# Gated cross-attention and top-2 experts on one core: statistics in a later slot, sums kept in the output array

**Trace summary.** The page is one execution under the profiler, slowest core; times in us unless marked ns, Lnnn a source line. Parts: engine busy times, 40 slices in busy tenths (PEclk is TensorE's granted clock), DMA queues, the critical chain, the costliest instruction groups (busy, mean ns, idle before and its releaser), DMA issues. The chain is left out here.

```text
span 2198.7 us, 29442 instructions
## 1 busy us (share of the span) xinstructions
PE 2071.1 (94%) x10526; PEld 1753.1 (80%) x10526; DVE 1461.1 (66%) x2118; ACT 1097.2 (50%) x1993; POOL 812.5 (37%) x562
## 2 busy tenths in 40 slices
PE   8899999998999999999999999999999996749995
PEld 6788888887888888878888888888888884737774
DVE  5676677776766777867667777677666665773331
ACT  4455555554555555645555556555555553423332
POOL 1333333453333333523333334333333332154553
PEclk9999999999999999999999999999999998559998
DMA  4565555445565555456655554454444442734666
GB/s 138 135 144 125 124 121 124 116 115 145 126 143 122 122 120 120 105 131 163 144 125 125 125 120 116 110 147 112 112 114 113 113 94 91 239 106 90 107 107 142
DMA packets 248720, 274.33 MB, mean 125 GB/s; under 512 B 100728, under 2 KB 182648, under 8 KB 248512
## 3 DMA queue, kind: packets, MB, share of 16 engines
q1 hardware_dynamic: 238544, 247.64, 45.8%
q0 software_dynamic: 9888, 24.81, 5.9%
q10 hardware_dynamic: 144, 0.00, 0.0%
HBM read 118.40 MB, written 26.02 MB: 66 GB/s over the span
## 5 line engine op out<-in xcount | busy, mean ns | idle before, releaser
L410 POOL TENSOR_TENSOR pT_lo<-moved,pT_hi 128x512 fp32r<-128x512 f32 x252 | 326.5, 1307 | 651.5 <-ACT pT_hi L445 612.1
L481 ACT ACTIVATE probs<-ps_scores,neg_max 128x1024 f32<-128x1024 f32 x252 | 281.4, 1117 | 143.3 <-DVE neg_max L569 115.1
L569 DVE TENSOR_REDUCE neg_max<-ps_scores 128x1 f32<-128x1024 f32 x256 | 313.3, 1224 | 35.2 <-PE ps_scores L23 24.3
L576 DVE STREAM_TRANSPOSE blocks<-probs 128x1024 f32<-128x1024 f32 x252 | 311.4, 1236 | 0.0
L21 PE MATMUL ps_proj<-wvp_hi,ctxT_hi 128*128 128x256 f32 x1024 | 291.6, 285 | 13.4 <-DVE kT_second_lo L544 8.4
L445 ACT ACTIVATE pT_hi<-moved 128x512 fp32r<-128x512 f32 x504 | 276.9, 625 | 40.3 <-DMA moved<-blocks 35.7
L22 PE MATMUL ps_proj<-wvp_lo,ctxT_hi 128*128 128x256 f32 x1024 | 290.8, 284 | 0.0
L23 PE MATMUL ps_proj<-wvp_hi,ctxT_lo 128*128 128x256 f32 x1024 | 290.7, 284 | 0.0
L544 DVE TENSOR_TENSOR v_lo<-ps_proj,v_hi 128x256 fp32r<-128x256 f32 x256 | 106.1, 415 | 175.7 <-ACT v_hi L445 174.8
L21 PEld LDWEIGHTS ps_proj<-wvp_hi,ctxT_hi 128*128 128x128 f32 x1024 | 196.7, 192 | 24.7 <-DVE kT_second_lo L544 8.2
L21 PE MATMUL ps_proj<-ctxT_hi,wqk_hi 128*128 128x512 f32 x512 | 202.5, 396 | 1.9 <-DVE ctxT_lo L544 1.9
(11 more groups left out here) (220 smaller groups left out, 4403.0 us busy)
## 6 DMA issues: line engine op xcount, KB each, us to landing
moved<-blocks SPq DMA_DIRECT2D x1008, 128.0 KB, 2.4
wqk_raw<-in_L_xattn_Wk_dram SPq DMA_DIRECT2D x64, 256.0 KB, 3.4
wqk_raw<-in_L_xattn_Wq_dram SPq DMA_DIRECT2D x64, 256.0 KB, 3.2
wv_raw<-in_L_xattn_Wv_dram SPq DMA_DIRECT2D x32, 512.0 KB, 5.1
wo_raw<-in_L_xattn_Wo_dram SPq DMA_DIRECT2D x64, 256.0 KB, 2.6
w_raw<-_ffn_expert_gate_up_dram SPq DMA_DIRECT2D x32, 256.0 KB, 3.8
stage<-in_ctx_dram SPq DMA_DIRECT2D x96, 64.0 KB, 2.5
stage<-in_x_dram SPq DMA_DIRECT2D x4, 1024.0 KB, 6.2
```

The source lines that it names most:

```text
L410: nc.gpsimd.tensor_tensor(out, whole, high.bitcast(F32), ALU.subtract).then_inc(ready, 1)
L481: nc.scalar.activation(probs[:, i % 2] if n < N - 1 else last_probs[:, i], ps_scores[i % 2][:], ACT.Exp, bias=neg_max[:, ring, i:i + 1], a ...
L569: nc.vector.tensor_reduce(neg_max[:, ring, i:i + 1], ps_scores[i % 2][:], AX_X, ALU.max, negate=True).then_inc(max_ready, 1)
L576: nc.vector.transpose(blocks[:, :, i].rearrange("p c k j -> p k c j"), probs[:, i % 2].rearrange("p (k c j) -> p k c j", c=NB, j=BLK)).the ...
```

**Timings so far.**

| what | value |
|---|---|
| median of 3 runs | 2203.88 us (2199.91 to 2203.98) |
| profiled execution | 2200.57 us, span 2198.7 us |
| PE busy | 2071.1 us (94%) |
| DVE busy | 1461.1 us (66%) |
| ACT busy | 1097.2 us (50%) |
| POOL busy | 812.5 us (37%) |
| PE in 1984 to 2180 us (expert tiles) | 191.41 of 196 us, clock 1.00 |

**Reference program.**

```python
x = x + tanh(g_xattn[0]) * xattn(layernorm(x), ctx, Wq, Wk, Wv, Wo)     # x (4, 512, 512), ctx (4, 1024, 512), 16 heads of 128
x = x + tanh(g_ffn[0]) * ffn(layernorm(x), router, gate_up, down)       # 8 experts, top 2, inner width 256

def xattn(xn, ctx, ...):
    q = (xn @ Wq).reshape(b, sq, H, HD) / sqrt(HD); k = (ctx @ Wk)...; v = (ctx @ Wv)...
    return (softmax(q @ k.T) @ v).reshape(b, sq, H * HD) @ Wo

def ffn(hs, ...):
    probs = softmax(hs @ router.T); scores, idx = top_k(probs, 2); scores /= sum(scores)
    # each token's row goes through its two experts: h = up * silu(gate), row = h @ down[e]
    return zeros.at[token_slots].add(rows * scores)
```

**Change tried.** Each step of the layer norm's preparation stands one slot later in the batch, and so does the store of the rows. The array `sums` is the output array itself. A padding slot's index is as before (beyond the last token's row), and the indirect DMA is given a bound that leaves such rows out. The copy at the end is gone.

```diff
         PREPARATION = {
-            1: [(("k", 0), [("ln_stats", (0, 1))]), (("q", 0), [("ln_stats", (2, 3))]), (("v", 2), [("ln_aggr", 0)])],
-            2: [(("q", 0), [("ln_std", 0)]), (("v", 2), [("ln_rstd", 0), ("ln_rows", (0, 1))])],
-            3: [(("k", 0), [("ln_rows", (2, 3))])],
+            2: [(("k", 0), [("ln_stats", (0, 1))]), (("q", 0), [("ln_stats", (2, 3))]), (("v", 2), [("ln_aggr", 0)])],
+            3: [(("q", 0), [("ln_std", 0)]), (("v", 2), [("ln_rstd", 0), ("ln_rows", (0, 1))])],
+            4: [(("k", 0), [("ln_rows", (2, 3))])],
...
-                if r == 3:
+                if r == 4:
                     sp.wait_ge(xn_ready, QT * (b + 1))
...
                 nc.gpsimd.indirect_dma_start(sums, bass.IndirectOffsetOnAxis(ap=slot_sum[:, j:j + 1], axis=0),
-                                             y[:, parity], None, compute_op=ALU.add).then_inc(y_added[parity], 16)
+                                             y[:, parity], None, bounds_check=T - 1, oob_is_err=False,
+                                             compute_op=ALU.add).then_inc(y_added[parity], 16)
...
             for parity in range(2):
                 sp.wait_ge(y_added[parity], 16 * len(range(parity, TILES, 2)))
-            for part in range(PARTS):
-                sp.dma_start(out_v[part], sums_v[part]).then_inc(out_stored, 16)
-            sp.wait_ge(out_stored, 16 * PARTS)
...
-    sums = nc.dram_tensor("sums", [B * S + 2 * P, D], F32, kind="Internal").ap()
-    x2 = sums[0:B * S].rearrange("(b s) d -> b s d", b=B)
+    sums = out.rearrange("b s d -> (b s) d")
+    x2 = out
```

More of the change, by code:

```diff
@@ L1218, in expert_tiles @@
 def expert_tiles(nc, h_rows, sums, out, ident, slot_token, slot_sum, tile_expert, tile_edge, weights):
-    T, D = sums.shape[0] - 2 * P, sums.shape[1]
+    T, D = sums.shape
     E, KW = weights[0].shape[1:3]
@@ L1228, in expert_tiles @@
     assert TILES % 2 == 1 and TILES >= 5
[L1229 to L1232, removed]
     with ExitStack() as stack:
@@ L1274, in expert_tiles @@
         former_added = sem("e_former_added")
-        out_stored = sem("e_out_stored")
         def over_tiles(eng, step):
```

**Effect.** Run time went down by 1.8%.

| | median | runs |
|---|---|---|
| before | 2202.08 us | 4 (2199.91 to 2203.98) |
| after | 2161.48 us | 4 (2160.66 to 2164.66) |
| after, measured again beside other runs of before | 2165.61 us | 4 (2162.94 to 2167.72); before there 2202.39 us |

The ratio of the first measurement is 0.9819, 95% interval 0.9802 to 0.9836; of the second 0.9834, interval 0.9818 to 0.9850. So the kernel is about 37 to 41 us faster.

The account below looks back on a forecast made before the run. TensorE was taken to bound attention, busy outside a few holes; nothing overlapped the final copy. From 2203.9 us, 24 us for the statistics' waits and 15 us for the copy gave 2165 us, 8 times in 10 between 2157 and 2177.

Parts of the forecast that it names:

- the statistics' wait: Attention, second slot of first three batches: VectorE's waits for x rows vanish one slot later, saving 24 us.
- The idle time: Attention, around VectorE's three waits: TensorE idles 17.4 us, all of it expected to be won back.
- another wait, behind the moved pieces: Attention: a slot's first products need pieces moved by DMA shortly before, so another wait may take some gain; no size.
- The clock's share: Attention, after the three waits: TensorE's lowered clock costs 11.9 us, of which about 7 us would be won back.
- The copy at the end (15 us forecast): Kernel's end: nothing overlaps the copy, 15.3 us to the span's end; without it the kernel is 15 us shorter.
- the adds are off the path except the last few: Expert tiles: GpSimd issues an add in 1.55 us while a tile takes TensorE 5 us, so most adds cost nothing.
- 1 or 2 us at the end: Last expert tiles: they may be mostly padding, so leaving out padding rows may give 1 or 2 us more.
- the feared dearer issue: Expert tiles, strongest way to slower: at 5 us an issue the 39 adds set the pace, 2206 us; slower 0.02.
- The array that holds the residual rows: Residual rows in the output array: where they live changes no transfer's size; no gain or loss counted.

**Why the prediction was right, with one term missed.**

2165 us was forecast, between 2157 and 2177; measured were 2161.48 and 2165.61 us. Seven traces were kept: the kernel before, the whole change twice, the statistics' place changed alone, the output array with the bound and without the copy alone, the row bound alone, and the kernel before with the x rows loaded sooner. By stretches:

| stretch | without the part in question | with it | difference |
|---|---|---|---|
| start to last store of a result (statistics' waits gone) | 1851.1, 1850.0, 1846.9 | 1827.3, 1826.9, 1826.5, 1826.0 | -22.7 us |
| last store to first add (routing; residual rows in the output array) | 137.5, 140.0, 140.1, 139.6 | 140.0, 141.0, 139.9 | +1.0 us, within the scatter |
| first to last add (row bound) | 190.2, 190.0, 190.5 | 191.9, 192.6, 192.0, 192.4 | +2.0 us |
| last add's issue to the end (no copy, bound) | 19.9, 19.9, 20.0 | 4.1, 4.1, 4.1 | -15.8 us |
| sum | | | -35.5 us |

The spans of the two traces of the whole change are 35.8 and 36.3 us shorter than the trace of before. The first medians lie 40.6 us apart; of that, 4.7 us come from which runs were traced (before 1.5 us below its median, after 3.2 us above it).

- **Main cause, the statistics' wait (24 us forecast, about 22 measured).** The prediction said that VectorE's waits of 9.28, 6.66 and 6.53 us for the x rows leave TensorE idle for 17.4 us and give it a lower clock afterwards, and that a slot later nothing of it is left. With the statistics' place changed alone the kernel took 2180.3 us beside 2201.74 us: 21.4 us. The waits were gone, and in three stretches of 16 us around their places TensorE was busy 14.12, 16.00 and 16.00 us in place of 9.43, 10.50 and 10.63 us. The Trainium skill (TensorE: Matmul & The Clock Gate, "Architectural detail: the array is 16× 32×32, not 1× 128×128") calls VectorE's queue a strict FIFO; this trace agrees, since the high half of the keys was ready at 60.3 us and its low half still waited behind the statistics until 68.73 us.
- **Why the rows were late.** They were loaded behind 16 moves of blocks, which took the issuing queue 10.2 us (51.5 to 61.7 us). With the load issued ahead of them, at 39.1 us, and the statistics left in the old slot, the kernel took 2179.38 us: 22.4 us faster, the same gain within the intervals. So the data was late; that VectorE had no room for the statistics in the old slot is ruled out.
- **The idle time (17.4 us forecast, 15.5 measured).** Of the 17.4 us of idle TensorE 1.9 us stayed, in one wait for the low half of the second part of the keys. ScalarE made the high half of it only after waiting 3.25 us for the moved blocks. This fits what the prediction had allowed for, that another wait, behind the moved pieces, might take a part.
- **The clock's share (about 7 us forecast).** Of the measured 22 us, 15.5 are idle time, and the remaining 7 fit the lower clock. An estimate from rows of the kernel before gives about 8 us: TensorE was busy 2.54, 1.74, 4.00, 8.00 and 8.00 us at a clock of 0.51, 0.50, 0.71, 0.69 and 0.67 behind its three holes, and each busy time times what its clock lacks to 1.00 adds up to 8.4 us. No run holds the clock alone, so this share is worked out and not shown. In 68 to 76 us of the kernel before the clock was granted at 0.51, its level of 1.2 GHz, after four microseconds in which TensorE was busy 1.14 us. The Trainium skill (TensorE: Matmul & The Clock Gate, "Part 1: The HAM clock gate") has the clock at full or half rate, 2.4 or 1.2 GHz; the trace agrees, with 1.00 and 0.50 to 0.51 in the stretches that lie within one level.
- **The copy at the end (15 us forecast).** From the last add's issue to the end of the span 19.9 us became 4.1 us, 15.8 us less. Of it 1.9 us came from the row bound: with the bound alone the copy began 2.7 us after the last add's issue and not 4.6 us. The other 13.9 us are the copy.
- **The step that missed: "the adds are off the path except the last few".** The prediction let the bound give 1 or 2 us at the end and cost nothing. It gave the 1.9 us, but all four traces of kernels with the bound have 191.9 to 192.6 us from the first add to the last, the three without it 190.0 to 190.5 us. About 1.8 of these 2.0 us arise among the first six of the 39 adds. GpSimd's issue of an add stayed at 1592 ns (the prediction's 1.55 us is the last add alone), so the feared dearer issue did not come, and the adds did not land later either (median 4.7 to 4.8 us from issue to landing with the bound, 4.9 us in the kernel before). TensorE's wait for gathered rows, summed over its matmul and weight-load rows, was 4.2 to 4.3 us in the three traces without the bound and 7.4 to 9.7 us in the four with it. The gathers are issued by the same queue between the adds, so this is where the loss reaches TensorE; why the gathered rows come later with the bound stays open. With the bound alone the kernel took 2203.33 us beside 2201.74 us (ratio 1.0009, 0.9999 to 1.0018): no gain by itself. It is the price of leaving the copy out in this way, as the output array has no rows for padding.
- The array that holds the residual rows changed nothing that shows: with the output array, the bound and no copy, but the statistics as they were, the kernel took 2188.18 us, 13.6 us less, where 15.8 less 2.0 is 13.8.

**What to carry to other kernels.**

Ask of each in-order step that waits for a transfer when that transfer was issued, not only how long it takes: here 1 MB landed in 6 us but stood behind 10 us of issues and behind the wait ahead of them, and either a later consumer or an earlier issue won back the same 22 us. A short wait on a helper engine cost here the idle time that it caused on the bounding engine and, by the estimate above, the time at the lower clock after it. A final copy that nothing overlapped went at nearly its full length (13.9 of 15.3 us), but what makes it unnecessary (here the bound) has to be run by itself, as its saving at the end (1.9 us) and its loss inside (2.0 us) cancelled here.

**What was not expected of the hardware.**

- The same hole in TensorE's work met different clocks. With VectorE's wait for the x rows 9.28 us before and 9.39 us with the row bound alone, the clock in 64 to 80 us was 0.68 and 0.89:

```profile
64.00:80.00 16.00, 9.31 (x46) 7.87 (x45) 11.48 (x15) 7.67 (x16) 4.55 (x4) 0.89 0.49 129
```

  TensorE was busy 9.43 and 9.31 us. And the 1.9 us of idle time that are left went with 0.89 in one trace of the whole change and with 1.00 in the other, and with 1.00 in the kernels with only the statistics moved or only the x rows loaded sooner. A single trace can therefore be some microseconds off in a stretch with such holes; the last store of the three kernels with the waits lies between 1846.9 and 1851.1 us, though other stretches than these can have a part in that.
- Adds whose padding rows are left out did not make the expert tiles faster: the queue of GpSimd's transfers moved 22.98 MB in place of 24.81 MB, and the tiles took 2.0 us longer.
